# The 192-to-48 mix with its weights as the loaded operand, on two column halves, and its result turned back

## The chip, the cores and the metric

One core of one Trainium2 chip runs the whole program. The metric is the device time of one execution in microseconds (us); lower is better. TensorE's clock has two levels here, 2.4 and 1.2 GHz; the profile gives it as a granted share, 1.00 or 0.50.

## The reference, cut to what matters

Everything is f32. The input is (16, 192, 128, 128). Layer 0 adds a 3x3 convolution of the group-normalised input to the input. Layer 1 group-normalises the result (32 groups of 6 channels) and then begins with a 1x1 mix of 192 channels to 48:

```python
def _c1x1(x, w, b=None):
    y = jnp.einsum('nchw,oc->nohw', x, w)
    return y if b is None else y + b[None, :, None, None]
...
    C1, C0 = (C // 4, C // 4 // 3)          # 48, 16
    x1 = _c1x1(x, conv1_w)                  # 192 -> 48
    x_0, x_05, x_1 = (x1[:, :C0], x1[:, C0:C1 - C0], x1[:, C1 - C0:C1])
    Fre = _frft2d(x_05.astype(C64), angle)  # transforms of the 16-channel planes
    fre = jnp.fft.rfft2(x_1)
    ...
    return _c1x1(jnp.concatenate([x_0o, ifrft, x_1o], axis=1), conv2_w)   # 48 -> 192
# --- layer 1 (conv_preact) ---
x = x + _L1_conv_ref(_gn(x), ...)
```

The mix x1 = W1 * gn(x) over all 128 x 128 pixels of an image is what the change touches. The normalisation is folded into it: its weights are W1 times the inverse deviation of each channel's group, and the means give a bias.

## The kernel before, in words

The 16 images are worked one after the other; an image lies in SBUF as `image` [128 rows h, 192 channels, 128 columns w]. Per image TensorE (PE) runs in one fixed order: the convolutions of layer 0 with banded matrices (L396 to L398), two small averages for the group statistics (L414, L416), then the **mix stage**, then the plane transforms (`plane_1` L462, `plane_2` L478), the phase and magnitude work, the inverse transforms and the final 48-to-192 mix (L621). Every engine has its own hand-written program, and the engines meet at semaphores only.

In the mix stage the 128 columns w are worked in 32 blocks of 4. For block b, `turn_columns(b)` (L439) turns 4 columns in two channel halves of 96: 8 transposes [128 h x 96 c] into two PSUM banks, [96 c x 512]. ScalarE (ACT, L653, semaphore `turned_a`) copies the one bank and VectorE (DVE, L992, `turned_b`) the other to `work_r`, a ring of 4 blocks. `mix_block(b)` (L429) then makes 8 matmuls: the loaded operand is the turned data (96 x 128), the moving operand the weights `w1s` (96 x 48), two halves accumulated, so that the result stands with h on the partitions: [128 h x 48]. Two blocks share a PSUM bank (0 or 1 in turn), and DVE adds the bias and writes both to `mix` (`mix_out`, L1010). PE's order is turn 0, 1, 2, the bias product (L447), then mix b-3, turn b for b from 3 to 31, then mix 29, 30, 31. `mix_block(b)` waits for `turned_a` and `turned_b` of its own block only; `mix_block(2)` for `mix_ready`; from block 4 on each even one for the bank that `mix_out` frees. After the last `mix_out` `plane_1` begins. On DVE `turned_b(1)` stands behind the wait for the bias product and `bias_1` (L996). `hop` has 4 buffers of 512; in this stage 0 and 1 hold `mrep` and `const_o`, and 2 and 3 are free.

Of the kernel before, what the change touches and what calls it, by code (L numbers as in the profile page):

```python
# [13 lines left out]
C1, C0 = C // 4, C // 12  # L14
HALF = C // 2
# [119 lines left out]
def build(nc, x, tables, once, at, l0_w, l0_b, w1, w1_t, ws, ws_b, wf_in, wf_b, ww_t, ww_b,  # L135
          wp_t, wp_b, w0_t, w0_b, wc_t, wc_b, w2_t, out):
    f32 = mybir.dt.float32
    ALU = mybir.AluOpType
# [3 lines left out]
    with ctx:  # L142
        def sb(name, shape):
            return ctx.enter_context(nc.sbuf_tensor(name, shape, f32))

        def sem(name):
            return ctx.enter_context(nc.semaphore(name))


        image = sb("image", [128, C, W])  # L150
        mix = sb("mix", [128, W, C1 + 1])
        work_r = sb("work_r", [128, 4, C0 * W])
        FT = len(range(0, KW, WB)) * 128
        work_f = sb("work_f", [128, 2 * FT + 2 * C0 * KW])
        boxed = sb("boxed", [128, NBOX, H + 2])
        hop = sb("hop", [128, 4, 512])
        table = sb("table", [128, sum(k for _, k, o in at.values() if not o)])
        once_sb = work_r[:, 0, 0:sum(k for _, k, o in at.values() if o)]
        ps = ctx.enter_context(nc.psum_tensor("ps", [128, 8, 512], f32))

        def tab(name, rows=128):
            s, k, o = at[name]
            return once_sb[0:rows, s:s + k] if o else table[0:rows, s:s + k]
# [10 lines left out]
        wraw0 = sb("wraw0", [128, 10])  # L174
        band = sb("band", [128, 3, 128])
        w1t_sb = sb("w1t_sb", [HALF, 2, C1])
        w1s = sb("w1s", [HALF, 2, C1])
        blk_s = sb("blk_s", [128, 3, C0 * WO])
        blk_f = sb("blk_f", [128, C0 * WB])
        blk_p = sb("blk_p", [128, C0 * WB])  # L180
# [24 lines left out]
        col1 = sb("col1", [HALF, 2, 2])  # L205
        mrep = hop[0:HALF, 0, 0:2 * 128].rearrange("p (s h) -> p s h", s=2)
# [9 lines left out]
        def take(rows, cols):  # L216
# [29 lines left out]
        S = {k: sem(k) for k in (  # L246
            "weights_in", "setup_dve", "setup_pe", "ones_set",
            "x_parts", "x_mean", "x_dev", "x_var", "x_sd", "x_rstd", "centred", "conv", "y_out",
            "y_parts", "y_mean", "y_dev", "y_var", "y_sd", "mix_w", "mix_bias", "mix_ready",
            "y_turned", "turned_a", "turned_b", "mixed", "mix_out",  # L250
            "plane_1", "plane_1_out", "plane_2", "plane_2_out_r", "plane_2_out_f",
            "squares", "square_sum", "magnitude", "inverse", "tangent", "arctan", "sign", "corner", "fold", "phase",
            "turned", "turned_out", "box_turned", "box_turned_out", "mag_mixed", "mixed_out",
            "box_mixed", "box_mixed_out", "whole", "fraction", "sine", "z_im", "z_re",
# [102 lines left out]
        def _(pe):  # L357
            mm, turn = nc.tensor.matmul, nc.tensor.transpose
            ident = tab("ident")

            pe.wait_ge(S["setup_dve"], 1)
            for half in range(2):
                mm(ps[0:HALF, 0, half * C0:(half + 1) * C0], r_w1[:, half * HALF:(half + 1) * HALF], r_w0,
                   start=half == 0, stop=True, skip_group_check=True)
            for t in range(9):
                mm(ps[0:C0, 1, t * C0:(t + 1) * C0], r_ws.rearrange("o (c t) -> o t c", t=9)[:, t, :], r_ww,
                   start=t == 0, stop=True, skip_group_check=True)
# [33 lines left out]
            with pe.Fori(0, N) as n:  # L401
# [14 lines left out]
                mm(ps[:, 1, 0:G], tab("average"), dev[:], start=True, stop=True).then_inc(S["y_var"], 1)  # L416


                def mix_block(b):
                    pe.wait_ge(S["turned_a"], n * 32 + b + 1)  # L420
                    pe.wait_ge(S["turned_b"], n * 32 + b + 1)
                    if b == 2:
                        pe.wait_ge(S["mix_ready"], n + 1)
                    if b % 2 == 0 and b >= 4:
                        pe.wait_ge(S["mix_out"], n * 16 + b // 2 - 1)
                    for i in range(4):
                        o = ps[:, (b // 2) % 2, ((b % 2) * 4 + i) * C1:((b % 2) * 4 + i + 1) * C1]
                        for half in range(2):
                            last = mm(o, work_r[0:HALF, b % 4, (4 * half + i) * 128:(4 * half + i + 1) * 128],  # L429
                                      w1s[:, half, :], start=half == 0, stop=half == 1)  # L430
                    last.then_inc(S["mixed"], 1)

                def turn_columns(b):
                    if b >= 3:
                        pe.wait_ge(S["turned_a"], n * 32 + b - 2)
                        pe.wait_ge(S["turned_b"], n * 32 + b - 2)
                    for half in range(2):
                        for i in range(4):
                            last = turn(ps[0:HALF, 2 + 2 * (b % 3) + half, i * 128:(i + 1) * 128],  # L439
                                        image[:, half * HALF:(half + 1) * HALF, 4 * b + i], ident)  # L440
                    last.then_inc(S["y_turned"], 1)

                for b in range(3):
                    turn_columns(b)
                pe.wait_ge(S["mix_w"], n + 1)
                for half in range(2):
                    last = mm(ps[:, 1, 64:64 + C1], mrep[:, half, :], w1s[:, half, :], start=half == 0, stop=half == 1)  # L447
                last.then_inc(S["mix_bias"], 1)
                for b in range(3, 32):
                    mix_block(b - 3)  # L450
                    turn_columns(b)
                for b in range(29, 32):
                    mix_block(b)
                pe.wait_ge(S["mix_out"], n * 16 + 16)


# [147 lines left out]
                for t in range(16):  # L604
                    if t >= 4:
                        pe.wait_ge(S["t_turned_act" if t % 2 == 0 else "t_turned_dve"], n * 8 + t // 2 - 1)
                    for i in range(4):
                        j = 4 * t + i
                        last = turn(ps[0:T, t % 4, i * 128:(i + 1) * 128], mix[:, 2 * j:2 * j + 2, :], ident)
                    last.then_inc(S["t_turned"], 1)  # L610
                turned = work_r[:].rearrange("p a (b h) -> p (a b) h", h=128)
                for u, (c, m, w, v) in enumerate(FINAL_UNITS):
# [5 lines left out]
                    for bank in range(2):  # L618
                        o = ps[:, FINAL_BANK[u % 4] + bank, 0:w * m].rearrange("p (c w) -> p c w", w=w)
                        for i in range(w // 2):  # L620
                            last = mm(o[:, :, 2 * i:2 * i + 2], turned[0:T, (2 * v + bank) * (w // 2) + i, :],  # L621
                                      blk_o[0:T, c:c + m, :], start=i == 0, stop=True, skip_group_check=True)
# [3 lines left out]
        def _(act):  # L626
            act.wait_ge(S["setup_dve"], 3)
            with act.Fori(0, N) as n:
# [17 lines left out]
                        x_sd(q + 1)  # L646
                act.wait_ge(S["y_var"], n + 1)
                nc.scalar.activation(tiny[:], ps[:, 1, 0:G], ACT.Sqrt, bias=eps_t[:]).then_inc(S["y_sd"], 1)
                for b in range(32):
                    act.wait_ge(S["y_turned"], n * 32 + b + 1)  # L650
                    if b >= 4:
                        act.wait_ge(S["mixed"], n * 32 + b - 3)
                    nc.scalar.copy(work_r[0:HALF, b % 4, 0:512], ps[0:HALF, 2 + 2 * (b % 3), :]).then_inc(S["turned_a"], 1)  # L653
                act.wait_ge(S["mixed"], n * 32 + 32)

                pa = n * 2 * PAIRS

# [170 lines left out]
        def _(dve):  # L828
            v = nc.vector
# [11 lines left out]
            v.memset(eps_t[:], EPS)  # L841
            v.memset(half_pi[:], math.pi / 2)
            v.memset(bias_0[:], 0.0)
            dve.wait_ge(S["weights_in"], 19 * 16)
            v.memset(boxed[:], 0.0)
            v.tensor_scalar(r_bsr, tab("average", C0), r_bs, 128.0, ALU.mult, ALU.mult)
# [73 lines left out]
            def one_image(n, more):  # L920
# [19 lines left out]
                for q in range(Q):  # L940
                    for i in range(GQ):
# [7 lines left out]
                        o = ps[:, CONV_BANK[g % 3]:CONV_BANK[g % 3] + 2, 0:3 * W]  # L949
# [3 lines left out]
                        for j in range(2):  # L953
                            last = v.bn_stats(yparts[:, i, 6 * j:6 * j + 6], image[:, g * CG + 3 * j:g * CG + 3 * j + 3, :])  # L954
# [11 lines left out]
                    last = v.bn_aggr(ymv[:, q * GQ + GQ - 1, :], yparts[:, GQ - 1, :])  # L966
# [10 lines left out]
                for j, src in enumerate((rstd1, mean1)):  # L977
                    last = v.tensor_tensor(prod[:, j], member,
                                           src[0:HALF].rearrange("p (s g) -> p s g", s=1).broadcast_to([HALF, 2, G]), ALU.mult)
                link(last)  # L980
                link(v.tensor_reduce(col1[:].rearrange("p a b -> p (a b)"), prod[:].rearrange("p a b g -> p (a b) g"), AX.X, ALU.add))
                for half in range(2):
                    v.tensor_scalar(w1s[:, half, :], w1t_sb[:, half, :], col1[:, 0, half:half + 1], None, ALU.mult)
                    last = v.tensor_scalar(mrep[:, half, :], tab("average", HALF), col1[:, 1, half:half + 1], 128.0,
                                           ALU.mult, ALU.mult)
                last.then_inc(S["mix_w"], 1)

                def turned_b(b):
                    dve.wait_ge(S["y_turned"], n * 32 + b + 1)
                    if b >= 4:  # L990
                        dve.wait_ge(S["mixed"], n * 32 + b - 3)
                    v.tensor_copy(work_r[0:HALF, b % 4, 512:1024], ps[0:HALF, 3 + 2 * (b % 3), :]).then_inc(S["turned_b"], 1)  # L992

                turned_b(0)
# [10 lines left out]
                    .then_inc(S["mix_ready"], 1)  # L1005
                dve.wait_ge(S["mix_ready"], n + 1)

                def mix_out(u):
                    dve.wait_ge(S["mixed"], n * 32 + 2 * u + 2)
                    v.tensor_tensor(mix[:, 8 * u:8 * u + 8, 0:C1],  # L1010
                                    ps[:, u % 2, 0:8 * C1].rearrange("p (w o) -> p w o", w=8),
                                    bias_1[:].rearrange("p (w o) -> p w o", w=1).broadcast_to([128, 8, C1]), ALU.add)\
                        .then_inc(S["mix_out"], 1)

                for b in range(2, 32):
                    turned_b(b)
                    if b >= 5 and b % 2:
                        mix_out((b - 5) // 2)
                mix_out(14)
                mix_out(15)  # L1020

# [122 lines left out]
                for u in range(PAIRS, 2 * PAIRS):  # L1144
                    p = u - PAIRS
# [7 lines left out]
                for u, (c, m, w, i) in enumerate(FINAL_UNITS):  # L1153
                    dve.wait_ge(S["final"], n * NF + u + 1)
                    y = image[:, c:c + m, 2 * w * i:2 * w * (i + 1)].rearrange("p c (b w) -> p b c w", b=2)
                    o = ps[:, FINAL_BANK[u % 4]:FINAL_BANK[u % 4] + 2, 0:w * m].rearrange("p b (c w) -> p b c w", w=w)
# [37 lines left out]
```

## Time and profile before

| | us |
|---|---|
| median of 3 runs (lowest, highest) | 6828.49 (6824.15, 6828.5) |
| span of the profiled execution | 6821.4 |
| median less span, what lies around the span | 7.1 |
| PE busy | 6257.9 (92% of the span) |
| DVE busy | 4050.0 (59%) |
| ACT busy | 1967.7 (29%) |
| mean granted TensorE clock | 0.951 |

PE is the engine at the limit over the whole; "PEld" is its weight load, which runs beside its matmuls. One f32 matmul stands in the trace as two records with a load each (a transpose as one), so counts of matmul lines are twice those of the program. The records' durations overlap: a record's mean duration is longer than what a further record adds, so rates are read from starts, not from means.

### The profile page before, as it was taken

The numbers are of one execution on the slowest core, as the hardware profiler recorded it, in microseconds if no ns is written. First come the engines' busy times: TensorE is split into PE (matmuls) and PEld (weight loads), VectorE is DVE, ScalarE is ACT, GpSimd is POOL, SyncE is SP. The second block draws the span as 40 slices with busy tenths as digits, with TensorE's granted clock in tenths as the row PEclk, the third lists the DMA queues.
The fourth block names the chain that finished last, engine by engine and source line by source line (L and its number), as shares of the span: only waits on it lengthen the run. The fifth ranks groups of instructions, "written<-read, shape, count | busy, mean of one in ns | idle before, by whom it ended". The sixth has DMA issues, their size and how long they took to land.

```text
span 6821.4 us, 102617 instructions
## 1 busy us (share of the span) xinstructions
PE 6257.9 (92%) x37270; PEld 5255.6 (77%) x37270; DVE 4050.0 (59%) x7491; ACT 1967.7 (29%) x3120; POOL 778.8 (11%) x613
## 2 busy tenths in 40 slices
PE   7899898998989989899898998989989899898997
PEld 4877868778687886878868788687886878768787
DVE  6555575556755457564665656656456565565754
ACT  1321413224132241321323223232232422324222
POOL 0100202002020020200202002020020200202001
PEclk9999999999999999999999999999999999999998
DMA  3050050500405014050140501305023050220502
GB/s 84 1 149 1 9 141 1 149 1 19 131 1 149 1 29 121 1 149 1 41 109 1 149 1 52 98 1 149 1 62 87 1 149 1 72 78 1 149 1 75
DMA packets 796889, 411.69 MB, mean 60 GB/s; under 512 B 9568, under 2 KB 796080, under 8 KB 796208
## 3 DMA queue, kind: packets, MB, share of 16 engines
q1 hardware_dynamic: 796336, 404.29, 22.1%
q8 instruction: 350, 5.73, 0.3%
q14 instruction: 203, 1.66, 0.1%
HBM read 202.93 MB, written 201.33 MB: 59 GB/s over the span
## 4 chain that ended last, share of the span: by engine, by line
issue 88%; POOL 9%; PE 2%; POOLq 0%; DVE 0%; ACT 0%; DVEq 0%; ACTq 0%
POOL work_r L771 1%; POOL work_r L767 1%; POOL work_r L775 1%; POOL work_r L785 1%; POOL mix L817 1%; POOL work_f L785 1%; POOL work_f L775 1%; POOL work_f L767 1%; PE ps L621 1%; POOL work_r L779 1%; POOL work_f L779 1%; POOL work_f L771 1%; PE ps L563 0%; PE ps L564 0%; PE ps L579 0%
## 5 line engine op out<-in xcount | busy, mean ns | idle before, releaser
L429 PE MATMUL ps<-w1s,work_r 96*128 96x48 f32 x8192 | 975.7, 273 | 0.0
L429 PEld LDWEIGHTS ps<-w1s,work_r 96*128 96x128 f32 x8192 | 966.1, 194 | 0.0
L396 PE MATMUL ps<-image,band 128*128 128x384 f32 x2048 | 858.2, 501 | 5.9 <-ACT image L630 5.9
L397 PE MATMUL ps<-image,band 128*128 128x381 f32 x2048 | 835.2, 490 | 0.0
L398 PE MATMUL ps<-image,band 128*128 128x381 f32 x2048 | 831.9, 488 | 0.0
L992 DVE COPY work_r<-ps 96x512 f32<-96x512 f32 x512 | 349.9, 686 | 779.7 <-PE ps L439 777.7
L951 DVE SCALAR_TENSOR_TENSOR image<-ps,rstd,image 128x768 f32<-128x768 f32 x512 | 517.0, 1010 | 470.9 <-PE ps L398 470.9
L621 PE MATMUL ps<-blk_o,work_r 98*128 98x128 f32 x6144 | 713.1, 278 | 17.8 <-DVE image L1157 17.8
L621 PEld LDWEIGHTS ps<-blk_o,work_r 98*128 98x128 f32 x6144 | 698.8, 193 | 30.7 <-DVE image L1157 30.7
L630 ACT ACTIVATE image<-image,nmean 128x768 f32<-128x768 f32 x512 | 431.3, 922 | 895.9 <-DVE dev L930 769.7
L767 POOL TENSOR_TENSOR work_r<-work_r 128x512 f32<-128x512 f32 x64 | 80.5, 1258 | 5112.3 <-ACT work_r L675 5112.3
L397 PEld LDWEIGHTS ps<-image,band 128*128 128x128 f32 x2048 | 397.2, 194 | 281.1 <-issue 17.5
L398 PEld LDWEIGHTS ps<-image,band 128*128 128x128 f32 x2048 | 393.8, 192 | 272.2 <-issue 10.6
L653 ACT COPY work_r<-ps 96x512 f32<-96x512 f32 x512 | 298.4, 583 | 1012.5 <-PE ps L439 1012.5
L396 PEld LDWEIGHTS ps<-image,band 128*128 128x128 f32 x2048 | 387.8, 194 | 249.3 <-issue 8.3
L439 PE MATMUL ps<-table,image 128*96 128x128 f32 x4096 | 577.7, 287 | 0.0
L1157 DVE TENSOR_TENSOR image<-image,ps 128x1024 f32<-128x1024 f32 x384 | 466.0, 1214 | 149.2 <-PE ps L621 149.2
L906 DVE BATCH_NORM_STATS2 parts<-image 128x6 f32<-128x384 f32 x1024 | 494.2, 545 | 73.2 <-DMA image<-x 73.2
L439 PEld LDWEIGHTS ps<-table,image 128*96 128x96 f32 x4096 | 534.8, 198 | 2.8
L954 DVE BATCH_NORM_STATS2 yparts<-image 128x6 f32<-128x384 f32 x1024 | 522.4, 552 | 17.5
L462 PE MATMUL ps<-table,mix 128*128 128x256 f32 x1024 | 304.8, 431 | 10.4 <-DVE mix L1010 10.4
L635 ACT ACTIVATE tiny<-ps,eps_t 128x8 f32<-128x8 f32 x64 | 17.1, 268 | 996.3 <-PE ps L386 996.1
(201 smaller groups left out, 8464.1 us busy)
## 6 DMA issues: line engine op xcount, KB each, us to landing
image<-x SPq DMA_DIRECT2D x256, 768.0 KB, 9.0
out<-image SPq DMA_DIRECT2D x256, 768.0 KB, 7.8
table<-tables SPq DMA_DIRECT2D x1, 1098.0 KB, 5.1
work_r<-once SPq DMA_DIRECT2D x1, 334.0 KB, 5.3
w1t_sb<-w_t SPq DMA_DIRECT2D x1, 36.0 KB, 4.3
work_r<-w_t SPq DMA_DIRECT2D x1, 36.0 KB, 2.0
wraw<-l_w SPq DMA_DIRECT2D x1, 4.5 KB, 5.1
wraw<-l_b SPq DMA_DIRECT2D x1, 0.5 KB, 4.8
```

What stands on the lines that cost most here:

```text
L396: mm(o, band[:, 1, :], image[:, c, :], start=True, stop=False)
L397: mm(o[:, :, 1:W], band[:, 0, :], image[:, c, 0:W - 1], start=False, stop=False)
L398: last = mm(o[:, :, 0:W - 1], band[:, 2, :], image[:, c, 1:W], start=False, stop=True)
L429: last = mm(o, work_r[0:HALF, b % 4, (4 * half + i) * 128:(4 * half + i + 1) * 128], w1s[:, half, :], start=half == 0, stop=half == 1)
L439: last = turn(ps[0:HALF, 2 + 2 * (b % 3) + half, i * 128:(i + 1) * 128], image[:, half * HALF:(half + 1) * HALF, 4 * b + i], ident)
L621: last = mm(o[:, :, 2 * i:2 * i + 2], turned[0:T, (2 * v + bank) * (w // 2) + i, :], blk_o[0:T, c:c + m, :], start=i == 0, stop=True, skip ...
L630: nc.scalar.activation(image[:, group(g), :], image[:, group(g), :], ACT.Identity, bias=nmean0[:, g:g + 1]).then_inc(S["centred"], 1)
L906: linked[2] = v.bn_stats(parts[:, g, 6 * j:6 * j + 6], image[:, c:c + 3, :])
L951: v.scalar_tensor_tensor(y, o, rstd0[:, g:g + 1], y, ALU.mult, ALU.add).then_inc(S["y_out"], 1)
L954: last = v.bn_stats(yparts[:, i, 6 * j:6 * j + 6], image[:, g * CG + 3 * j:g * CG + 3 * j + 3, :])
L992: v.tensor_copy(work_r[0:HALF, b % 4, 512:1024], ps[0:HALF, 3 + 2 * (b % 3), :]).then_inc(S["turned_b"], 1)
L1157: v.tensor_tensor(y, y, o, ALU.add).then_inc(S["final_out"], 1)
```

## The change

The weights `w1s`, widened from 48 to 64 columns and padded with zeros, become the loaded operand, and the turned data (96 x 512) moves. `mix_pair(p)` works blocks 2p and 2p+1: for each channel half the one block goes to PSUM partitions 0 to 63 and the other to 64 to 127 of bank 0, which are the two column halves of the array. The result has output channels on the partitions. ACT copies the bank to `hop` 2 or 3 (`mixed_copied`), PE turns it back with four 128 x 128 transposes to bank 1 (`turn_mixed`), and DVE adds the bias from there. PE's order becomes mix p, turn back p-1, turn columns 2p+3 and 2p+4. The columns of a pair are now taken alternately, so that a transpose back gives two neighbouring columns.

```diff
-        w1s = sb("w1s", [HALF, 2, C1])
+        w1s = sb("w1s", [HALF, 2, 64])
...
-                def mix_block(b):
-                    pe.wait_ge(S["turned_a"], n * 32 + b + 1)
-                    pe.wait_ge(S["turned_b"], n * 32 + b + 1)
-                    if b == 2:
+                def mix_pair(p):
+                    for name in ("turned_a", "turned_b"):
+                        pe.wait_ge(S[name], n * 32 + 2 * p + 2)
+                    if p >= 1:
+                        pe.wait_ge(S["mixed_copied"], n * 16 + p)
+                    for half in range(2):
+                        for side in range(2):
+                            last = mm(ps[64 * side:64 * side + 64, 0, :], w1s[:, half, :],
+                                      work_r[0:HALF, (2 * p + side) % 4, half * 512:(half + 1) * 512],
+                                      start=half == 0, stop=half == 1)
+                    last.then_inc(S["mixed"], 1)
+
+                def turn_mixed(p):
+                    pe.wait_ge(S["mixed_copied"], n * 16 + p + 1)
+                    if p == 0:
                         pe.wait_ge(S["mix_ready"], n + 1)
-                    if b % 2 == 0 and b >= 4:
-                        pe.wait_ge(S["mix_out"], n * 16 + b // 2 - 1)
+                    else:
+                        pe.wait_ge(S["mix_out"], n * 16 + p)
                     for i in range(4):
-                        o = ps[:, (b // 2) % 2, ((b % 2) * 4 + i) * C1:((b % 2) * 4 + i + 1) * C1]
-                        for half in range(2):
-                            last = mm(o, work_r[0:HALF, b % 4, (4 * half + i) * 128:(4 * half + i + 1) * 128],
-                                      w1s[:, half, :], start=half == 0, stop=half == 1)
-                    last.then_inc(S["mixed"], 1)
+                        last = turn(ps[:, 1, i * 128:(i + 1) * 128], hop[:, 2 + p % 2, i * 128:(i + 1) * 128], ident)
+                    last.then_inc(S["mixed_turned"], 1)
...
-                                        image[:, half * HALF:(half + 1) * HALF, 4 * b + i], ident)
+                                        image[:, half * HALF:(half + 1) * HALF, 8 * (b // 2) + 2 * i + b % 2], ident)
...
-                for b in range(3, 32):
-                    mix_block(b - 3)
-                    turn_columns(b)
-                for b in range(29, 32):
-                    mix_block(b)
+                for p in range(16):
+                    mix_pair(p)
+                    if p >= 1:
+                        turn_mixed(p - 1)
+                    for b in (2 * p + 3, 2 * p + 4):
+                        if b < 32:
+                            turn_columns(b)
+                turn_mixed(15)
                 pe.wait_ge(S["mix_out"], n * 16 + 16)
...
+                def mixed_copied(p):
+                    act.wait_ge(S["mixed"], n * 16 + p + 1)
+                    nc.scalar.copy(hop[:, 2 + p % 2, :], ps[:, 0, :]).then_inc(S["mixed_copied"], 1)
+
                 for b in range(32):
                     act.wait_ge(S["y_turned"], n * 32 + b + 1)
                     if b >= 4:
-                        act.wait_ge(S["mixed"], n * 32 + b - 3)
+                        act.wait_ge(S["mixed"], n * 16 + b // 2 - 1)
                     nc.scalar.copy(work_r[0:HALF, b % 4, 0:512], ps[0:HALF, 2 + 2 * (b % 3), :]).then_inc(S["turned_a"], 1)
-                act.wait_ge(S["mixed"], n * 32 + 32)
+                    if b >= 2 and b % 2 == 0:
+                        mixed_copied(b // 2 - 1)
+                mixed_copied(15)
+                act.wait_ge(S["mixed_turned"], n * 16 + 16)
...
+            v.memset(w1s[:], 0.0)
...
-                def mix_out(u):
-                    dve.wait_ge(S["mixed"], n * 32 + 2 * u + 2)
-                    v.tensor_tensor(mix[:, 8 * u:8 * u + 8, 0:C1],
-                                    ps[:, u % 2, 0:8 * C1].rearrange("p (w o) -> p w o", w=8),
+                def mix_out(p):
+                    dve.wait_ge(S["mixed_turned"], n * 16 + p + 1)
+                    v.tensor_tensor(mix[:, 8 * p:8 * p + 8, 0:C1],
+                                    ps[:, 1, :].rearrange("p (w o) -> p w o", w=8)[:, :, 0:C1],
...
                 for b in range(2, 32):
                     turned_b(b)
-                    if b >= 5 and b % 2:
-                        mix_out((b - 5) // 2)
+                    if b >= 4 and b % 2 == 0:
+                        mix_out(b // 2 - 2)
```

## Rows read from the trace of the kernel before

**Rows 1.** The page, busy time: us (share of the span) xinstructions.
```profile
PE 6257.9 (92%) x37270; PEld 5255.6 (77%) x37270; DVE 4050.0 (59%) x7491; ACT 1967.7 (29%) x3120; POOL 778.8 (11%) x613
```

**Rows 2.** The page's costliest groups: line, engine, out<-in, count | busy us, mean ns.
```profile
L429 PE MATMUL ps<-w1s,work_r 96*128 96x48 f32 x8192 | 975.7, 273 | 0.0
L439 PE MATMUL ps<-table,image 128*96 128x128 f32 x4096 | 577.7, 287 | 0.0
L609 PE MATMUL ps<-table,mix 128*98 128x128 f32 x1024 | 115.3, 272 | 12.5 <-DVE mix L1147 12.5
```

**Rows 3.** Timeline of the mix stage in image 1: start us, us, engine, line, idle before.
```profile
604.31 1.00 PEld L439 LDWEIGHTS ps<-table,image 128*96 128x96 f32 x8
604.42 1.08 PE L439 MATMUL ps<-table,image 128*96 128x128 f32 x8
605.23 1.87 PEld L429 LDWEIGHTS ps<-w1s,work_r 96*128 96x128 f32 x16
605.34 1.88 PE L429 MATMUL ps<-w1s,work_r 96*128 96x48 f32 x16
605.62 0.58 ACT L653 COPY work_r<-ps 96x512 f32<-96x512 f32 x1 [2.14 <-PE ps L439]
605.64 0.69 DVE L992 COPY work_r<-ps 96x512 f32<-96x512 f32 x1 [1.83 <-PE ps L439]
606.95 1.00 PEld L439 LDWEIGHTS ps<-table,image 128*96 128x96 f32 x8
608.89 0.54 DVE L1010 TENSOR_TENSOR mix<-ps,bias 128x384 f32<-128x384 f32 x1
...
676.59 6.64 PEld L429 LDWEIGHTS ps<-w1s,work_r 96*128 96x128 f32 x48
```

**Rows 4.** Timeline of the convolutions and of the plane transforms: wide moving operands.
```profile
585.44 0.81 PE L396 MATMUL ps<-image,band 128*128 128x384 f32 x2
586.09 0.80 PE L397 MATMUL ps<-image,band 128*128 128x381 f32 x2
586.73 0.80 PE L398 MATMUL ps<-image,band 128*128 128x381 f32 x2
587.37 0.81 PE L396 MATMUL ps<-image,band 128*128 128x384 f32 x2
```

**Rows 5.** Timeline: a product that starts on an empty array.
```profile
593.79 0.41 PE L414 MATMUL ps<-ymv,table 128*128 128x32 f32 x2 [2.41 <-DVE ymv L966]
```

**Rows 6.** Timeline of the stage's start: first mix and the second DVE copy.
```profile
599.99 1.95 PE L429 MATMUL ps<-w1s,work_r 96*128 96x48 f32 x16
600.31 0.68 DVE L992 COPY work_r<-ps 96x512 f32<-96x512 f32 x1
```

**Rows 7.** Timeline of the stage's end and of the stage behind it.
```profile
683.43 0.56 DVE L1010 TENSOR_TENSOR mix<-ps,bias 128x384 f32<-128x384 f32 x1 [4.26 <-PE ps L429]
684.04 4.26 PEld L462 LDWEIGHTS ps<-table,mix 128*128 128x128 f32 x12 [0.81 <-DVE mix L1010]
688.63 0.59 ACT L662 COPY hop<-ps 128x512 f32<-128x512 f32 x1 [0.29 <-PE ps L462]
```

**Rows 8.** PE by windows of 1 us: window, length, busy (records), granted clock, DMA.
```profile
679.00:680.00 1.00, 1.00 (x12) 1.00 0.00 0
680.00:681.00 1.00, 1.00 (x10) 0.83 0.00 0
681.00:682.00 1.00, 1.00 (x7) 0.50 0.00 0
686.00:687.00 1.00, 1.00 (x4) 0.50 0.00 0
687.00:688.00 1.00, 1.00 (x5) 0.75 0.00 0
688.00:689.00 1.00, 1.00 (x6) 1.00 0.00 0
```

More of the change, by code:

```diff
@@ L249, in build @@
             "y_parts", "y_mean", "y_dev", "y_var", "y_sd", "mix_w", "mix_bias", "mix_ready",
-            "y_turned", "turned_a", "turned_b", "mixed", "mix_out",
+            "y_turned", "turned_a", "turned_b", "mixed", "mixed_copied", "mixed_turned", "mix_out",
             "plane_1", "plane_1_out", "plane_2", "plane_2_out_r", "plane_2_out_f",
@@ L446, in _ @@
                 for half in range(2):
-                    last = mm(ps[:, 1, 64:64 + C1], mrep[:, half, :], w1s[:, half, :], start=half == 0, stop=half == 1)
+                    last = mm(ps[:, 1, 64:64 + C1], mrep[:, half, :], w1s[:, half, 0:C1], start=half == 0, stop=half == 1)
                 last.then_inc(S["mix_bias"], 1)
-                for b in range(3, 32):
-                    mix_block(b - 3)
-                    turn_columns(b)
-                for b in range(29, 32):
-                    mix_block(b)
+                for p in range(16):
[6 more added lines that the diff above has]
+                turn_mixed(15)
                 pe.wait_ge(S["mix_out"], n * 16 + 16)
@@ L982, in one_image @@
                 for half in range(2):
-                    v.tensor_scalar(w1s[:, half, :], w1t_sb[:, half, :], col1[:, 0, half:half + 1], None, ALU.mult)
+                    v.tensor_scalar(w1s[:, half, 0:C1], w1t_sb[:, half, :], col1[:, 0, half:half + 1], None, ALU.mult)
                     last = v.tensor_scalar(mrep[:, half, :], tab("average", HALF), col1[:, 1, half:half + 1], 128.0,
@@ L990, in turned_b @@
                     if b >= 4:
-                        dve.wait_ge(S["mixed"], n * 32 + b - 3)
+                        dve.wait_ge(S["mixed"], n * 16 + b // 2 - 1)
                     v.tensor_copy(work_r[0:HALF, b % 4, 512:1024], ps[0:HALF, 3 + 2 * (b % 3), :]).then_inc(S["turned_b"], 1)
```

## The prediction

> **What bounds the kernel now.** I read the page's busy times first: PE is busy for 92% of the span, DVE for 59%, ACT for 29% [rows 1], so a gain must come out of PE's time, or out of waits that PE suffers. The costliest groups come next: the mix (L429) is the largest one, and not one of its records had idle time before it [rows 2]. The timeline of the mix stage then shows a fixed beat. The 8 transposes of a block start at 604.31, its 8 matmuls at 605.23, the next transposes at 606.95: 0.92 us and 1.72 us [rows 3]. The beat is held to the end: from the loads at 605.23 to those at 676.59 are 27 blocks, 2.643 us each [rows 3]. PE is never idle in it, and ACT's and DVE's copies (0.58 and 0.69 us per block) lie beside it. So here PE's own work is the limit, and one pair of blocks costs 5.29 us.
>
> What in that work is the limit? 16 records in 1.72 us are 107.5 ns each, for only 48 moving columns. Wide operands give the rate of moving: 2 x (384 + 381 + 381) columns from 585.44 to 587.37, 1.93 us, are 0.842 ns a column [rows 4]. 48 columns would be 40 ns; it is the load of 128 columns that takes the 107. The swap of operands attacks just that: few loads, long moves.
>
> **The change part by part**, for one pair at the full clock.
>
> (a) Removed: 32 records of L429, 2 x 1.72 = 3.44 us.
>
> (b) Added: 4 products with 512 moving columns, each in two records (the 16 images x 32 blocks x 8 products give 4096, and the group counts 8192 [rows 2]), of 512 x 0.842 = 0.43 us. The trace has no product on half of the columns, so how much the two halves overlap must be bounded. If not at all, 8 x 0.43 = 3.44 us: just what is removed. If fully, 4 x 0.43 = 1.72 us. I take a value between them, from the order of the instructions. Records start in their program order in every timeline row, and the two records of a product follow each other on the same half. So the order is A A B B A A B B, where A and B are the halves. The first A runs alone; the second A can have the first B beside it; the second B can have the next A; and so on. That makes 5 slots in place of 8: 2.15 us. That the halves do run beside each other is the assumption that I cannot read from a row; for it speaks that the records already show a load beside a matmul (PEld and PE busy at once throughout [rows 3]) and that each half has its own cells, its own moving data and its own PSUM partitions. The Trainium skill (TensorE: Matmul & The Clock Gate, Part 3) reports tiles on different column groups running concurrently, starts about 4 ns apart, 2.38 times the rate with three of them, and says that matmuls begin and end in program order; no run here shows it yet.
>
> (c) Added: 4 transposes back. The two kinds of transposes in the trace cost 0.92/8 = 115 ns [rows 3] and 115.3/1024 = 113 ns [rows 2]: 0.46 us.
>
> (d) A change of array shape between half-width products and full-width transposes, twice a pair. No row has it. Below: nothing. Above: both changes empty the array. A product on an empty array takes 0.41 us for its two records [rows 5], of which two streamed ones would take 0.215, so 0.20 us each. The change into the mix falls into the wait of (e), so I take one of the two, 0.20 us. The Trainium skill (TensorEngine Tiling (Array Packing), Tiling Modes) states that a change of tiling mode drains the engine, which speaks against this change; without such a drain the sum would be 0.20 us a pair lower.
>
> (e) The new wait. `mix_block(b)` used blocks turned three steps earlier. `mix_pair(p+1)` needs block 2p+3, which is turned only one block earlier. From the start of a block's transposes (604.31) to the end of DVE's copy (605.64 + 0.69) are 2.02 us [rows 3]. A release by DVE costs 0.05 us (683.43 + 0.56 to 684.04 [rows 7]), and a first load leads its matmul by 0.11 (605.23 to 605.34 [rows 3]): 2.18 us, where two blocks of transposes take 1.84. So PE waits 0.34 us a pair for `turned_b`. Behind the waiting `mix_pair` in PE's queue stand the turn back and the next transposes, all late with it. ACT's new copy (0.59 us, like L662 [rows 7]) and DVE's `mix_out` (0.54, unchanged [rows 3]) come before the transposes' results are there, and cost nothing; uncovered, they would cost their 0.59 and 0.54 us.
>
> Sum of a pair: 2.15 + 0.20 + 0.46 + 2.18 = 4.99 us against 5.29, a gain of 0.30.
>
> (f) The edges, by image. Start: the first mix runs at 599.99; now it needs block 1, whose DVE copy ends at 600.31 + 0.68 = 600.99 [rows 6]. With 0.16 for release and load that is 601.15, 1.16 us late. Then the first pair without a turn back, 2.15 + 0.20 + 2.18 = 4.53; 14 pairs, 69.86; the last products, 2.15. Tail: ACT starts 0.28 us after the stream ends (605.34 to 605.62 [rows 3]), copies 0.59, release and load 0.16, turn back 0.46, DVE starts 0.28 later, 0.54, release 0.05: 2.36 us, all on the path, as nothing hides it. Together 80.06 us from 599.99 to the first load of `plane_1`. Before it is 684.04 - 599.99 = 84.05 us [rows 6, 7]. The gain is 3.99 us an image.
>
> (g) The clock. From 676.59 on PE did only 48-column products, and at 680.8 the granted clock fell to 1.2 GHz; it rose again at about 687.5 [rows 3, 8]. The part before 683.4 is inside the 84.05 us above. The part from 684.04 to 687.5 slows `plane_1` by half of 3.46 us, 1.73 us. After the change no stretch of narrow products is left, and I take it that the clock stays up; the bounds are 0 and 1.73 us.
>
> Setup gains one memset, under a microsecond once. Total: 16 x (3.99 + 1.73) = 91.5 us. Against the profiled span of 6821.4 us that is 6730; what lies around the span is 7.1 us, and by the median of 6828.5 the forecast is **6737 us**, 1.3% faster. Its own range: without (d) 16 x 16 x 0.20 = 51 us less, 6686; with both changes of shape exposed 51 more, without (g) 28 more: 6816.
>
> **The rivals.**
> - **No overlap.** The halves run one after the other, for instance since the second half's stream waits for the end of the first. Then (b) is 3.44, not 2.15: 1.29 us a pair, 20.6 an image, 330 us in all: 7067 us, 3.5% slower; without (d), 7016. The point from which it decides: the products may take 2.45 us a pair (2.15 + 0.30), 5.7 slots, before the beat is slower than now. For it: no row shows two matmuls streaming at a time. Against it: what stands under (b). This is the rival on the other side, and also the case in which the change doesn't do what it says.
> - **Full overlap.** The pairs of records interleave over the halves, 4 slots: 0.43 us a pair less, 6.9 an image, 110 in all: 6627 us, 2.9% faster. For it: nothing forbids it but the order of starts, in which I read A A B B. The Trainium skill's span for packed tiles (the same Part 3: one matmul and 4 ns per further tile) would give this.
> - **Overlap, but eaten.** Emptying the array costs twice what (d) says at each change, or the loads of one half wait for the other: 0.3 to 0.4 us a pair more, 77 to 100 us: 6815 to 6840.
>
> **How the numbers follow.** Five slots 0.42, no overlap 0.28, full overlap 0.17, eaten 0.09, else 0.04. The likeliest gives the time. No overlap has more than 0.2, so the range must reach to it: up to 7080, with a little for loads of the second half that don't run ahead. Downward 6620 takes in the centre of full overlap, not its lower half. So 6620 to 7080 leaves out about 0.15; the likeliest case's own range is 6686 to 6816. A measurement of this kernel can tell about 0.2% (14 us) from no change. Faster by more than that: five slots and full overlap, and a little of the rest, 0.61; within it 0.06; slower 0.33.
>
> **What the profile after would show.** For (b): the start of the first product of a pair to the start of the turn back, about 2.35 us for five slots, 3.6 for none, 1.9 for four; the records of the two halves would stand at staggered starts, and 8 of them would be busy for less than 8 x 0.43. For (d): a gap between the last product and the first transpose back of 0.2 us over the stream. For (e): `mix_pair` waits for DVE L992 in each pair by some 0.3 us. For (f): the first products 1.2 us later after the bias product, and 2.4 us from the last product to `plane_1`. For (g): a granted clock of 1.00 where `plane_1` begins. The prediction is wrong if the halves don't overlap, if a change of shape costs much more than an empty array, or if the wait for `turned_b` is met by a slower copy, since ACT's and DVE's copies now read PSUM while wide products write it.

## The result and the profile after

| | before | after |
|---|---|---|
| median, us | 6827.32 | 6576.88 |
| lowest to highest | 6824.15 to 6828.5 | 6572.87 to 6589.99 |
| span of the profiled execution | 6821.4 | 6588.2 |
| mean granted TensorE clock | 0.951 | 0.955 |

The ratio is 0.9638, 95% interval 0.9624 to 0.9651: 3.6% faster, 250 us. The forecast was 6737 us with a range from 6620 to 7080. The time lies below the range, beyond even the rival with full overlap (6627).

The page of the kernel after, busy times [rows 1]:

```profile
PE 5993.7 (91%) x32150; PEld 4598.4 (70%) x32150; DVE 4070.1 (62%) x7492; ACT 2129.2 (32%) x3376; POOL 784.1 (12%) x613
```

And its costliest groups, columns as in [rows 2]; L426 is the product in the new form, L447 the turn of the columns:

```profile
L426 PE MATMUL ps<-work_r,w1s 96*64 96x512 f32 x2048 | 495.9, 604 | 49.4 <-DVE work_r L1011 35.8
...
L447 PE MATMUL ps<-table,image 128*96 128x128 f32 x4096 | 527.7, 284 | 0.0
```

The mix went from 975.7 us of PE to 495.9. Its 2048 records move 512 columns each, 0.43 us by the rate of [rows 4], so one after the other they would take 880 us: the records overlap. The timeline of one pair shows how (the kernel after, image 1; L438 is the turn back, L1011 DVE's copy):

```profile
601.03 0.20 PEld L426 LDWEIGHTS ps<-work_r,w1s 96*64 96x64 f32 x4 [0.25 <-issue]
601.04 1.94 PE L426 MATMUL ps<-work_r,w1s 96*64 96x512 f32 x8
...
601.51 0.15 PEld L426 LDWEIGHTS ps<-work_r,w1s 96*64 96x64 f32 x2 [0.28 <-issue]
601.94 0.15 PEld L426 LDWEIGHTS ps<-work_r,w1s 96*64 96x64 f32 x2 [0.28 <-issue]
602.90 0.42 PEld L438 LDWEIGHTS ps<-table,hop 128*128 128x128 f32 x4 [0.81 <-issue]
602.91 0.66 PE L438 MATMUL ps<-table,hop 128*128 128x128 f32 x4
...
603.40 1.94 PE L447 MATMUL ps<-table,image 128*96 128x128 f32 x16
...
604.59 0.69 DVE L1011 COPY work_r<-ps 96x512 f32<-96x512 f32 x1 [0.43 <-PE ps L447]
605.40 0.20 PEld L426 LDWEIGHTS ps<-work_r,w1s 96*64 96x64 f32 x4 [0.26 <-issue]
605.41 1.94 PE L426 MATMUL ps<-work_r,w1s 96*64 96x512 f32 x8
```

The loads come as four, two, two, 0.43 us apart, and in each slot two records start within 0.01 us of each other: both halves take one record each per slot, and eight records need four slots, 1.72 us. From one pair to the next are 605.41 - 601.04 = 4.37 us, against 5.29 before. Of these 1.87 go from the first product to the turn back, 0.49 to the turned columns, 2.01 to the next product.

The end of the stage and the first work of the next one, same kernel [rows 7]:

```profile
649.37 1.94 PE L426 MATMUL ps<-work_r,w1s 96*64 96x512 f32 x8 [0.95 <-DVE work_r L1011]
...
652.55 0.66 PE L438 MATMUL ps<-table,hop 128*128 128x128 f32 x4 [0.65 <-DVE mix L1029]
653.24 0.56 DVE L1029 TENSOR_TENSOR mix<-ps,bias 128x384 f32<-128x384 f32 x1 [0.75 <-PE ps L438]
653.85 2.72 PEld L473 LDWEIGHTS ps<-table,mix 128*128 128x128 f32 x12 [0.89 <-DVE mix L1029]
```

The last turn back does not wait for ACT's copy alone but for the bias add before it (DVE L1029), since bank 1 is single. PE by windows of 1 us in the same place [rows 8], the granted clock is the last column but two:

```profile
652.00:653.00 1.00, 0.45 (x4) 1.00 0.00 0
653.00:654.00 1.00, 0.35 (x3) 1.00 0.06 16
654.00:655.00 1.00, 1.00 (x5) 1.00 0.00 0
```

PE is idle for over half of two windows and the clock stays up; the fall of [rows 8] is gone here. It is not gone from every image. In the kernel before, the clock is down at the start of `plane_1` in all 16 images of the profiled execution; after, it falls there in one, image 10, where `plane_1` begins at 4332.49:

```profile
4331.00:4332.00 1.00, 0.66 (x4) 1.00 0.00 0
4332.00:4333.00 1.00, 0.51 (x1) 0.85 0.00 0
4333.00:4334.00 1.00, 1.00 (x4) 0.50 0.00 0
```

### The profile page after: what moved, and what is told of

Same layout as the page of the kernel before. It is cut to its first block, busy times and chain, and to the rows that moved or that the text cites. A ratio compares the mean times of both kernels' runs of the same rounds, so it can differ in the third digit from the quotient of the medians.

```text
span 6588.2 us, 92890 instructions
## 1 busy us (share of the span) xinstructions
PE 5993.7 (91%) x32150; PEld 4598.4 (70%) x32150; DVE 4070.1 (62%) x7492; ACT 2129.2 (32%) x3376; POOL 784.1 (12%) x613
## 4 chain that ended last, share of the span: by engine, by line
issue 87%; POOL 10%; PE 2%; POOLq 0%; DVE 0%; ACT 0%; DVEq 0%; ACTq 0%
POOL work_r L789 1%; POOL work_r L785 1%; POOL work_r L793 1%; POOL work_r L803 1%; POOL mix L835 1%; POOL work_f L803 1%; POOL work_f L793 1%; POOL work_f L785 1%; PE ps L632 1%; POOL work_r L797 1%; POOL work_f L797 1%; POOL work_f L789 1%; PE ps L574 0%; PE ps L575 0%; PE ps L590 0%
## 5 line engine op out<-in xcount | busy, mean ns | idle before, releaser
L426 PE MATMUL ps<-work_r,w1s 96*64 96x512 f32 x2048 | 495.9, 604 | 49.4 <-DVE work_r L1011 35.8
L447 PE MATMUL ps<-table,image 128*96 128x128 f32 x4096 | 527.7, 284 | 0.0
L447 PEld LDWEIGHTS ps<-table,image 128*96 128x96 f32 x4096 | 500.5, 189 | 16.0 <-issue 13.0
L1011 DVE COPY work_r<-ps 96x512 f32<-96x512 f32 x512 | 349.9, 686 | 157.4 <-PE ps L447 155.4
L1029 DVE TENSOR_TENSOR mix<-ps,bias 128x384 f32<-128x384 f32 x256 | 142.7, 557 | 466.0 <-PE ps L438 466.0
L426 PEld LDWEIGHTS ps<-work_r,w1s 96*64 96x64 f32 x2048 | 127.7, 136 | 240.0 <-issue 223.6
```

Source lines behind the costliest of these rows:

```text
L426: last = mm(ps[64 * side:64 * side + 64, 0, :], w1s[:, half, :], work_r[0:HALF, (2 * p + side) % 4, half * 512:(half + 1) * 512], start=ha ...
```

## The experiments

### Do the halves stream together: full width

```diff
-        w1s = sb("w1s", [HALF, 2, 64])
+        w1s = sb("w1s", [HALF, 2, 128])
...
-                            last = mm(ps[64 * side:64 * side + 64, 0, :], w1s[:, half, :],
+                            last = mm(ps[:, 0, :], w1s[:, half, :],
...
```

> The changed kernel, but the loaded weights are 128 columns wide, so each of the four products of a pair takes the whole array and all partitions of bank 0; the second block overwrites the first, so half of the mix is left out of the output. Theory, the two halves stream at the same time and that is the gain: here 8 slots of 0.43 us follow each other, 3.44 us in place of 1.72 a pair, and there is no change of array shape, so the 0.15 us before the turn back goes; a pair is 4.37 + 1.57 = 5.94 us and the time about 6577 + 400 = 6980 us. Rival, the records of the changed kernel are merely drawn side by side and the gain comes from the fewer loads: then the stream of a pair stays near 1.72 us and the time stays near 6577.

Measured: 6977.05 us (6975.65 to 6977.78), ratio to the kernel before 1.022 (1.0203 to 1.0237). Its beat in the timeline:

```profile
620.09 3.70 PE L426 MATMUL ps<-work_r,w1s 96*128 96x512 f32 x8
...
623.62 0.60 PE L438 MATMUL ps<-table,hop 128*128 128x128 f32 x4
...
624.06 1.93 PE L447 MATMUL ps<-table,image 128*96 128x128 f32 x16
...
626.06 3.27 PE L426 MATMUL ps<-work_r,w1s 96*128 96x512 f32 x7
```

The beat is 5.97 us (expected 5.94), the products alone 3.53. Swapping the operands without the halves is 2.2% slower than before: with 3.44 us of streams it removes nothing and adds the turn back and a wait. All of the gain needs the two halves. The turned columns to the next product take 2.00 us here, as in the changed kernel (2.01), though no shape changes: that stretch is set by DVE's copy in both, for the first load of the products starts 0.12 us after the end of the copy here (625.93 to 626.05) as there (605.28 to 605.40).

### The same in the half-width shape: one half only

```diff
-                            last = mm(ps[64 * side:64 * side + 64, 0, :], w1s[:, half, :],
+                            o = ps[64 * side:64 * side + 64, 0, :] if p == 0 else ps[0:64, 0, :]
+                            last = mm(o, w1s[:, half, :],
...
```

> The changed kernel, but from the second pair of an image on both blocks are written to partitions 0 to 63, that is through one and the same column half; one block of each pair is left out of the output. Theory: 64-column products on one half follow each other, 3.44 us a pair, about 6577 + 15 x 16 x 1.72 = 6990 us. Beside the run with full width it prices the change of array shape: if a change costs what it seems to in the changed kernel, 0.15 us before the turn back, this one is 0.15 us a pair or more slower than full width (36 us in all); if the 0.15 us is something else, the two have the same pair.

Measured: 6975.22 us (6971.65 to 6978.66). The loads of one pair, which now come one by one, 0.43 us apart:

```profile
621.67 0.19 PEld L427 LDWEIGHTS ps<-work_r,w1s 96*64 96x64 f32 x2 [0.25 <-issue]
622.16 0.14 PEld L427 LDWEIGHTS ps<-work_r,w1s 96*64 96x64 f32 x1 [0.29 <-issue]
622.59 0.14 PEld L427 LDWEIGHTS ps<-work_r,w1s 96*64 96x64 f32 x1 [0.29 <-issue]
...
624.30 0.14 PEld L427 LDWEIGHTS ps<-work_r,w1s 96*64 96x64 f32 x1 [0.29 <-issue]
625.25 0.42 PEld L439 LDWEIGHTS ps<-table,hop 128*128 128x128 f32 x4 [0.81 <-issue]
```

So narrow products are no faster by themselves; they overlap only where they go to different halves. The beat is 6.07 us (621.68 to 627.75), 0.10 more than at full width. Over 15 pairs and 16 images that is 24 us, against 28 us (16 x 1.72) that the first pair of each image, still on both halves, saves: the equal medians agree with that. As to the shape, in both kernels a load starts when the record before it begins to stream. At full width the turn back streams straight on. Here, where a change of shape lies between, the last record but one starts at 624.30, so the last ends at 624.30 + 0.86 = 625.16, and the turn back's first load comes at 625.25, uncovered.

### In which order the records start: block by block

```diff
-                    for half in range(2):
-                        for side in range(2):
+                    for side in range(2):
+                        for half in range(2):
```

> The changed kernel with the two inner loops swapped: both channel halves of the first block, then both of the second, so eight records in the order A A A A B B B B in place of A A B B A A B B. Theory 1, starts follow the order of the program strictly and the changed kernel gets its four slots since the two records of a product are interleaved over the halves when they are issued: here only one slot can be shared, 7 slots of 0.43 = 3.0 us, a pair of 5.6 us, about 6577 + 330 = 6905 us. Theory 2, each half takes its own records as they come, and those of the other half run ahead: four slots again, 1.72 us, the time within 0.2% of 6577. Theory 3, the ahead-running is limited to a product: 5 or 6 slots, 6690 to 6800 us.

Measured: 6579.7 us (6575.79 to 6584.49), theory 2. The loads:

```profile
620.53 0.21 PEld L426 LDWEIGHTS ps<-work_r,w1s 96*64 96x64 f32 x4 [0.26 <-issue]
621.01 0.16 PEld L426 LDWEIGHTS ps<-work_r,w1s 96*64 96x64 f32 x2 [0.27 <-issue]
621.44 0.16 PEld L426 LDWEIGHTS ps<-work_r,w1s 96*64 96x64 f32 x2 [0.27 <-issue]
622.41 0.42 PEld L438 LDWEIGHTS ps<-table,hop 128*128 128x128 f32 x4 [0.81 <-issue]
```

The pattern is four, two, two again, and the beat 4.37 us, although all four records of block B stand behind all four of block A. With starts in program order, the first record of block B could not start before the last one of block A, and that would be seven slots; so the records of one half do pass waiting records of the other. The rows from which I read that starts keep the program's order hold no two products on different halves, and could not show this.

### What the new wait costs: turn back last

```diff
                     mix_pair(p)
-                    if p >= 1:
-                        turn_mixed(p - 1)
                     for b in (2 * p + 3, 2 * p + 4):
                         if b < 32:
                             turn_columns(b)
-                turn_mixed(15)
+                    turn_mixed(p)
```

> The changed kernel, but PE's order is mix p, turn columns 2p+3 and 2p+4, turn back p (not p-1 ahead of the columns). Theory, the 0.17 us between the last transpose and the next products is the wait for DVE's copy of block 2p+3: the turn back now lies in it, a pair goes from 4.37 to about 4.20 us, the turn back before the last pair is hidden, and the last one no longer waits for the one before: about 3.3 us an image, 6525 us. Rival, the 0.17 us is the change of array shape: a pair stays 4.37 us, and only the end of the stage gains, about 0.9 us an image, 6563 us.

Measured: 6535.62 us (6532.58 to 6541.86), ratio 0.9575 (0.9559 to 0.9591) to the kernel before, and 38 us under the changed kernel beside the later runs (below). Between the two expectations:

```profile
620.35 1.94 PE L426 MATMUL ps<-work_r,w1s 96*64 96x512 f32 x8
...
622.21 2.03 PE L447 MATMUL ps<-table,image 128*96 128x128 f32 x16
...
624.08 0.60 PE L438 MATMUL ps<-table,hop 128*128 128x128 f32 x4
...
624.62 1.94 PE L426 MATMUL ps<-work_r,w1s 96*64 96x512 f32 x8
```

The beat is 4.27 us, 0.10 less than 4.37, not 0.17 less. The wait is gone, and what it had covered came out; the next run ties that to the change into the half-width shape.

### What the changes of shape cost: full width, turn back last

```diff
-        w1s = sb("w1s", [HALF, 2, 64])
+        w1s = sb("w1s", [HALF, 2, 128])
...
-                            last = mm(ps[64 * side:64 * side + 64, 0, :], w1s[:, half, :],
+                            last = mm(ps[:, 0, :], w1s[:, half, :],
...
-                    if p >= 1:
-                        turn_mixed(p - 1)
...
+                    turn_mixed(p)
```

> The kernel with the turn back last, and the loaded weights 128 columns wide as in the run with full width (half of the mix is left out of the output). No wait and no change of array shape is left in the beat. Theory, what the kernel with the turn back last has over its own streams (4.27 - 1.72 - 1.84 - 0.46 = 0.25 us a pair) is the price of its two changes of shape: here the beat is 3.44 + 1.84 + 0.46 = 5.74 us. Rival, the 0.25 us are something that every switch between products and transposes costs: 5.99 us.

Measured: 6916.66 us, one run.

```profile
614.25 3.60 PE L426 MATMUL ps<-work_r,w1s 96*128 96x512 f32 x8
...
617.69 1.93 PE L447 MATMUL ps<-table,image 128*96 128x128 f32 x16
...
619.45 0.60 PE L438 MATMUL ps<-table,hop 128*128 128x128 f32 x4
...
619.89 3.60 PE L426 MATMUL ps<-work_r,w1s 96*128 96x512 f32 x8
```

The beat is 5.64 us and has no gap: 3.44 for the products, 1.76 for 16 transposes (110 ns each, not 115), 0.44 for four. The theory holds, and its price was too low: the half-width kernel with the same order has 4.27 - (1.72 + 1.76 + 0.44) = 0.35 us a pair over its streams, which goes with its two changes of shape. Its trace shows where: at each change the first load starts 0.09 us after the last slot has ended, and the first slot of the new shape is longer than those behind it, by 0.10 us for the transposes and by 0.05 us for the products. Full width with the order of the changed kernel had 5.97, so there the wait for DVE's copy is 5.97 - 5.64 = 0.33 us.

### The changed kernel again, and an earlier start

The changed kernel once more beside the next two:

> The changed kernel once more, on the chip of the next two runs: 6570 to 6590 us, a beat of 4.37 us a pair. It is the base for what the runs beside it give.

Measured: 6573.89 us (6570.9 to 6575.59), ratio 0.9631 (0.9616 to 0.9646), span 6570.6, beat 4.37 us (602.74 to 607.11). Then, on top of the turn back last:

```diff
                 turned_b(0)
+                turned_b(1)
                 dve.wait_ge(S["mix_bias"], n + 1)
                 v.tensor_tensor(bias_1[:], bias_0[:], ps[:, 1, 64:64 + C1], ALU.subtract)
-                turned_b(1)
```

> The kernel with the turn back last, and DVE copies its half of block 1 (turned_b(1)) ahead of the wait for the bias product instead of behind bias_1. Theory, the first products of an image wait for this copy alone (an idle of 0.9 us ahead of them in the trace): they start about 0.85 us earlier, 14 us in all, 6522 us. Rival, PE is held by something else at the start (the bias product, ACT's copy of block 1), or the later bias_1 holds the first turn back: less than 5 us.

Measured: 6526.31 us (6516.35 to 6541.06), ratio to the kernel before 0.9555 (0.9542 to 0.9569). The start of the stage, L455 being the bias product, with the turn back last alone:

```profile
580.47 0.54 PE L455 MATMUL ps<-w1s,hop 96*128 96x48 f32 x4
...
581.91 1.94 PE L426 MATMUL ps<-work_r,w1s 96*64 96x512 f32 x8 [0.89 <-DVE work_r L1009]
```

and with the earlier copy:

```profile
580.91 0.54 PE L455 MATMUL ps<-w1s,hop 96*128 96x48 f32 x4
...
581.39 1.94 PE L426 MATMUL ps<-work_r,w1s 96*64 96x512 f32 x8
```

The way from the bias product to the first mix fell from 1.44 to 0.48 us, as the theory has it: 15 us in all. Over the 16 images, the way from the bias product to `plane_1` takes 1094.2 us in place of 1108.4. In the medians 9 us appear, and the two kernels' runs overlap, so the time alone does not settle this step; the trace does. The profiled execution is the slowest of the five (6541.06), and in it the clock falls at the start of `plane_1` in 6 of 16 images, at about 1.65 us each; with the turn back last alone it does so in none. Whether the edit makes this more frequent is open. By the median this is the fastest version tried, 4.5% under the kernel before.

### Why the clock fell: the kernel before with a wide tail

```diff
-                            last = mm(o, work_r[0:HALF, b % 4, (4 * half + i) * 128:(4 * half + i + 1) * 128],
-                                      w1s[:, half, :], start=half == 0, stop=half == 1)
+                            a = work_r[0:HALF, b % 4, (4 * half + i) * 128:(4 * half + i + 1) * 128]
+                            if b < 29:
+                                last = mm(o, a, w1s[:, half, :], start=half == 0, stop=half == 1)
+                            else:
+                                last = mm(ps[:, 6, 0:128], a, tab("average", HALF), start=half == 0, stop=half == 1)
```

> The kernel before, but the products of the last three blocks of an image (29 to 31) move 128 columns of a constant table into a free bank instead of the 48 columns of the weights; their results are left out of the output. Records and loads are as many as before. Theory, the clock fell to 1.2 GHz because the stage ends in 48-column products only: now it stays at 2.4 GHz into plane_1, the three blocks take 5.2 us instead of 6.7, and plane_1 begins at full clock, 1.5 + 1.7 us an image, 50 us in all, 6775 us. Rival, the clock falls because of the stage's end (the wait for the last bias add): it falls here too, and the time is within 0.2% of the kernel before.

Measured: 6769.66 us (6769.1 to 6771.6), ratio 0.9918 (0.9904 to 0.9931). Timeline, then PE by windows:

```profile
675.50 5.52 PE L433 MATMUL ps<-table,work_r 96*128 96x128 f32 x48
681.67 3.02 PE L465 MATMUL ps<-table,mix 128*128 128x256 f32 x12 [0.65 <-DVE mix L1013]
```

```profile
676.00:680.00 4.00, 4.00 (x38) 1.00 0.00 0
680.00:684.00 4.00, 3.35 (x20) 1.00 0.00 0
684.00:688.00 4.00, 4.00 (x21) 1.00 0.00 0
```

48 records with 48 loads, as before, but they move 128 columns, and the clock stays at 2.4 GHz through them, through the wait for the bias add and into `plane_1`. The same number of records took 6.70 us busy before and takes 5.52 here; the stage's last 48 records to the first load of `plane_1` went from 7.45 us [rows 3, 7] to 6.28 (675.39, where their loads begin, to 681.67). The run took 57 us of 6826 off. In the profiled executions 13 us of it lie between the bias product and `plane_1` and 30 us in the first group of `plane_1`, over the 16 images; the rest lies outside the stage. The edit changes the width together with the table that is moved and the bank that is written; these two were not varied alone.

## Why the prediction was wrong, step by step

**What bounds the stage** was right: PE's work, and in it the load of 128 columns per record. The mix's PE time fell with the swap, and every change of PE's beat showed in the time.

**Step (b) failed, the five slots.** The mechanism, halves that stream beside each other, was right; the count was not. It is four slots, 1.72 us, as the loads in pairs show. The step rested on the order A A B B and on starts that keep it. The run block by block shows that even A A A A B B B B gives four slots. This is 0.43 us a pair and 110 us in all, the largest part of the miss; the rival with full overlap had it, with 0.17.

The Trainium skill (TensorE: Matmul & The Clock Gate, Part 3) has tiles on different column groups run concurrently, and the trace agrees: full width against two halves is 8 slots against 4. Its statement that matmuls begin and end in program order does not fit the run block by block, and there the measurement decides.

**Step (e), the wait, was named rightly and summed too high.** In a beat without changes of shape it costs 0.33 us, as against 0.34 predicted. But the stretch from the first transpose to the next product, which the sum took at 2.18 us, measured 2.01 (603.40 to 605.41). I had taken 1.33 us from the first load of the transposes to the start of DVE's copy; that load lies beside the stream before, and from the first record it is 1.19. At the end I had added 0.11 for a load's lead; after an idle the product starts 0.01 us behind its load, at full width too (620.08 to 620.09). The release by DVE I had at 0.05, and it took 0.12. So the agreement of 0.33 with 0.34 is in part luck: the stretch is only 2.00 - 1.76 = 0.24 us longer than the transposes' own slots, and the other 0.09 us is the products' slower start behind the wait (3.53 against 3.44).

**Step (d), the change of shape**, was taken as 0.20 us a pair with one of the two hidden. With both exposed they cost 0.35 us together, near the 0.40 of the upper bound. The changed kernel shows the way out (1.87 - 1.72 = 0.15 us before the turn back and 0.49 - 0.44 = 0.05 in it, the 0.20 predicted) and hides part of the other in the wait. The Trainium skill (TensorEngine Tiling (Array Packing), Tiling Modes) says that a change of mode drains the engine; the trace fits that, with 0.35 us for two changes and none at full width.

Apart from (b), a pair was predicted at 0.20 + 0.46 + 2.18 = 2.84 us and measured at 4.37 - 1.72 = 2.65. That 0.19 us, over 14 to 15 pairs, is another 45 us or so.

**Step (f), the edges.** Start: predicted 1.16 us late. From the bias product (599.61 before) to the first mix it went from 0.38 us to 1.44, so 1.06. Tail: predicted 2.36 us from the end of the last products, measured 653.85 - (649.37 + 1.72) = 2.76. The miss is that `turn_mixed(15)` also waits for `mix_out(14)`, as both use bank 1.

**Step (g), the clock**, was right in the main: the granted clock is 1.00 where `plane_1` begins, and it stays there in 15 of the 16 images. Its part behind the stage was priced at 1.73 us an image. From the first load of `plane_1` to the first record of the next group (L478 before, L489 after) the time went in image 1 from 4.39 us (684.04 to 688.43) to 2.86 (653.85 to 656.71), 1.53; over all images it went from 75.9 us to 47.3, 1.79 an image. Image 10 still needs 4.48 us there. In the second profile of the changed kernel two images do. In the wide tail the clock stays up at that place in all 16 images, so the fall in every image went with what the last products moved, and not with the stage's end alone. What brings it down now and then in the changed kernel, behind two idle stretches of PE, is open.

**The sum by the traces.** Over the 16 images, from the bias product to the first load of `plane_1` are 1345.6 us before and 1141.7 after: 203.9 us, where the prediction had 16 x 3.99 = 64. (In image 1 it is 84.43 us, 599.61 to 684.04, and 71.22, 582.63 to 653.85.) With 28.6 us at the start of `plane_1` that is 232.5 of the 233.2 us between the two spans. The medians are 250 us apart because the profiled execution of the changed kernel is the slowest of its four (6589.99). The second profile of the same kernel has a span of 6570.6 us, with 1139.9 us for the same stretch: nearly all of the 17.6 us between the two lies outside it. The first profile has 595 us at 1.2 GHz and the second 572, so the clock outside this stretch is the likely cause; what makes it fall there more or less often was not tested.

**The rivals.** No overlap had 0.28 and would have given 7067 us, or 7016 without the changes of shape; full width, which is that second case, measured 6977. It was dear to the range, which was stretched upward for it, while downward it stopped at the centre of full overlap and left no room for terms that were each summed a little high.

## What to carry to other kernels

Products with a narrow output (64 channels or fewer) and a long moving side can be laid on the two column halves of the array, and the order in which they are issued need not alternate; but the swap alone, without the halves, loses. Put other work of the array between the turning in and the products that need it, not ahead of it, and count the changes between half-width and full-width work, which cost here 0.35 us for two. When a stage ends in products that move few columns, look at the granted clock at its end: here 57 us hung on it.

## What the runs showed of the hardware that was not expected

- Records on one column half pass waiting records of the other: four slots of 0.43 us for eight records in either order. On one half alone the same eight take 3.44 us.
- Two changes of array shape a beat cost 0.35 us together; the first load behind a change starts 0.09 us after the last slot, where at full width the loads lie beside the stream before.
- Moving 128 columns in place of 48, at the same count of records and loads, kept the clock at 2.4 GHz and took 57 us from the kernel before. The wait for the bias add behind them did not bring the clock down in any of the 16 images. In the changed kernel the clock does fall at that place in one image of 16, and in two in the second profile.
